# One spare tensor of 32 bytes ahead of the overlaid memory

## The diff under test

A tensor `small("spacing", 8)`, 8 words or 32 bytes in each partition, is allotted behind the small tensors of `layers` and ahead of all that `overlay` lays out. Nothing reads or writes it.

```diff
         norm1, norm_2, norm3 = (Norm(nc, ctx, f"norm{n}", mem) for n in (1, 2, 3))
         route = Route(nc, ctx, expert_weight, a["temperature"], a["numbers"])
+
+        small("spacing", 8)
 
         def overlay(prefix, entries):
```

## What the kernel has to compute

```python
x = layernorm(x + pooled_attention(x))     # products with Wq, Wqa, Wk, Wka, Wv; cumulative sums over the sequence
x = layernorm(x + dense_ffn(x))            # dequantised: (silu(x Wg) * (x Wu)) Wd, inner width 2048
x = layernorm(x + lag_attention(x))        # 16 heads of 128: projections, short convolutions, rotation,
                                           # scores of the last 4 positions, gate, norm, output product
x = layernorm(x + experts(x))              # 8 experts of width 512, all computed, weighted by a router
```

## Baseline

| | |
|---|---|
| time, median of 3 | 3249.29 us (3247.24 to 3250.02) |
| the profiled execution | 3245.83 us, its span 3244.0 us |
| PE busy | 3070.1 us (95%), 13984 matmuls |
| DVE, ACT, POOL busy | 1752.0, 1182.7, 1106.9 us |
| granted TensorE clock, mean | 0.974 of full speed |
| 2400 to 2700 us (experts) | PE busy 300.00 us, 1293 matmuls, clock 1.00 |
| chain that ended last | PE 59%, DVE 14%, ACT 7% |

### One profiled run, no edit

One profiled execution on the slowest core, in us unless ns is written; L12 is line 12 of the kernel. 1 busy time (PEld: TensorE's weight loads), 2 busy tenths in 40 slices (PEclk: granted clock), 3 DMA queues, 4 the chain that ended last, 5 costly groups with the idle time before them and its releaser, 6 DMA issues.

```text
span 3244.0 us, 38080 instructions
## 1 busy us (share of the span) xinstructions
PE 3070.1 (95%) x13984; PEld 2485.0 (77%) x13984; DVE 1752.0 (54%) x2654; ACT 1182.7 (36%) x2546; POOL 1106.9 (34%) x742
## 2 busy tenths in 40 slices
PE   6887499999999999999999999889999999999997
PEld 5676388888877888888888888677888888888886
DVE  4566433333368888888888888854222222222225
ACT  4333222111235666666666665521112111121110
POOL 4555223222324344444434444313222322232221
PEclk9888699999999999999999999999999999999999
DMA  3000101000022222222222222211000100001001
GB/s 118 1 1 1 64 20 40 20 20 20 7 84 57 66 57 64 63 74 66 56 66 60 62 66 75 79 47 45 20 20 20 39 20 20 20 20 39 1 1 52
DMA packets 61802, 135.39 MB, mean 42 GB/s; under 512 B 9136, under 2 KB 9520, under 8 KB 60464
## 3 DMA queue, kind: packets, MB, share of 16 engines
q1 hardware_dynamic: 61616, 132.95, 13.4%
HBM read 90.71 MB, written 8.65 MB: 31 GB/s over the span
## 4 chain that ended last, share of the span: by engine, by line
PE 59%; DVE 14%; ACT 7%; issue 6%; POOL 0%; SPq 0%; DMA 0%; DVEq 0%; ACTq 0%; POOLq 0%
PE S L46 5%; PE S L45 5%; PE S L44 5%; PE A L44 5%; PE A L46 5%; PE A L45 5%; DVE lag_c L1606 4%; PE B L44 3%; PE B L45 3%; PE B L46 3%; PE OP L44 3%; PE OP L46 3%; PE OP L45 3%; ACT lag_values L1370 2%; ACT lag_gate L1361 1%
## 5 line engine op out<-in xcount | busy, mean ns | idle before, releaser
L736 POOL TENSOR_TENSOR ffn_in_lo<-ffn_inner,ffn_in_hi 128x512 fp32r<-128x512 f32 x192 | 251.5, 1311 | 1147.0 <-ACT ffn_in_hi L732 1147.0
L732 ACT ACTIVATE ffn_in_hi<-ffn_inner 128x512 fp32r<-128x512 f32 x192 | 121.2, 632 | 581.0 <-DVE ffn_inner L748 374.4
L46 PE MATMUL S<-xT_hi,ffn_w_lo 128*128 128x512 f32 x768 | 304.8, 397 | 0.0
L45 PE MATMUL S<-xT_lo,ffn_w_hi 128*128 128x512 f32 x768 | 304.8, 397 | 0.0
L44 PE MATMUL S<-xT_hi,ffn_w_hi 128*128 128x512 f32 x768 | 304.2, 396 | 0.0
L1606 DVE SCALAR_TENSOR_TENSOR lag_c<-A,lag_conv,lag_c 128x511 f32<-128x511 f32 (+2 forms) x192 | 142.9, 744 | 155.3 <-ACT lag_c L1427 155.2
L44 PE MATMUL A<-xT_hi,lag_w_hi 128*128 128x512 f32 x512 | 215.6, 421 | 8.1 <-DVE lag_c L1606 1.9
L1556 POOL TENSOR_TENSOR lag_r<-lag_c,lag_cos 128x512 f32<-128x512 f32 x64 | 83.0, 1297 | 391.3 <-DVE lag_c L1606 391.3
L44 PE MATMUL B<-xT_hi,lag_w_hi 128*128 128x512 f32 x512 | 209.2, 409 | 2.9 <-DVE lag_c L1606 2.9
L748 DVE TENSOR_TENSOR ffn_inner<-B,ffn_gated 128x512 f32<-128x512 f32 x64 | 44.3, 692 | 301.8 <-PE B L46 294.3
L748 DVE TENSOR_TENSOR ffn_inner<-S,ffn_gated 128x512 f32<-128x512 f32 x64 | 44.3, 692 | 301.6 <-PE S L46 301.1
(11 more groups left out here) (295 smaller groups left out, 8061.0 us busy)
## 6 DMA issues: line engine op xcount, KB each, us to landing
lag_raw<-in_head_weights SPq DMA_DIRECT2D x64, 256.0 KB, 4.6
lag_b_row<-lag_b_scratch SPq DMA_DIRECT2D x64, 256.0 KB, 3.4
lag_rot_q<-lag_r SPq DMA_DIRECT2D x128, 128.0 KB, 2.3
lag_rot_k<-lag_r SPq DMA_DIRECT2D x128, 128.0 KB, 2.4
ffn_raw<-in_expert_gate SPq DMA_DIRECT2D x16, 512.0 KB, 3.7
ffn_raw<-in_expert_up SPq DMA_DIRECT2D x16, 512.0 KB, 4.6
ffn_raw<-in_expert_down SPq DMA_DIRECT2D x16, 512.0 KB, 5.4
x_tok<-in_x SPq DMA_DIRECT2D x4, 1024.0 KB, 5.4
```

The source lines that it names most:

```text
L45: pe.matmul(out, lh, rl, start=False, stop=False)
L46: done = pe.matmul(out, ll, rh, start=False, stop=last and k == n - 1)
L732: act.activation(self.in_hi[t % 2][:, f, :], self.inner[f], ACT.Copy).then_inc(self.s_hhi, 1)
L736: pool.tensor_tensor(self.in_lo[t % 2][:, f, :], self.inner[f], f32(self.in_hi[t % 2][:, f, :]), ALU.subtract).then_inc(self.s_hlo, 1)
```

## A guess before measuring

TensorE was taken as the bound; 35 us (gate and up), some 4 us (first down products) and 16 us (lag projections) made 55 us, 3249 - 55 = 3194 us, with a range of 3178 to 3252.

## On the chip

Change in run time: -0.35%.

The kernel with the change takes 3236.55 us (median of 6, 3235.48 to 3239.27); the kernel before took 3247.93 us beside it (3247.24 to 3250.02). The ratio is 0.9965, with an interval of 0.9952 to 0.9978: 11.4 us faster, a fifth of what was forecast. The profiled execution took 3238.64 us, its span is 3236.9 us.

The account below looks back on a forecast made before the run.

Parts of the forecast that it names:

- PE bounds it, and starts of tensors set its pace: Whole kernel: TensorE bounds it (busy 397.50 of 400 us in the lag layer); moving every overlaid start 32 bytes changes matmul pace.
- Unlike places of the two operands cost about 7.5 ns: Matmuls with xT on 64 and weights 32 bytes off take 397 ns, those with like offsets 389.
- The doubt that xT could be slow for a reason of its own: xT is the only moving operand of all slow matmuls; if slow for another reason, 3249 us; within 0.2% given 0.30.
- The 3 ns by which the first down products ran late: First two down products after gate and up run 3 ns late; counted as some 4 us more gain.
- The change makes all offsets equal: Moving overlaid starts by 32 bytes should make moving and stationary offsets alike, saving 55 us in all.
- the 39 forecast: Gated layers: 35 us from 4608 gate and up products, some 4 us from the first two down products after them.
- The lag layer: 3072 lag projections would save 23 us, 16 of them kept, since VectorE is 85% busy and some PE time is waits.
- The rival, a slower time: Moving read and weight load collide on shared 64; down products lose 7.5 ns, gate and up stay: 3272 us; slower 0.05.
- One reading of places was too wide: Claimed x_tok, ident, xT and all tiles of the pooled attention start at multiples of 64 bytes.

## Looking back

### Why the prediction was right and wrong

**The cause of the outcome.** The change made the kernel 11.4 us faster because it moved the weights from 160 to 128 bytes past xT's place within 256 bytes. A matmul with xT moving and weights stationary went from 234.4 to 233.3 ns on average. That places 9.3 us of the 11.4 in the traces: 7.7 us in the gated layers, 1.6 us in the lag layer. A multiple of 64 has no part in it: with xT and the weights both 32 bytes off a multiple of 64, but 128 bytes apart, the kernel took 3236.68 us, against 3236.55 with the change and 3248.61 before.

**PE bounds it, and starts of tensors set its pace: right.** No instruction was added, PE stayed busy for 300.00 of 300 us, and it started 1299 matmuls in them instead of 1293. Moving tensors alone moved the time.

**Unlike places of the two operands cost about 7.5 ns: right for the places of the kernel before.** With the distance made zero by a spare tensor of 160 bytes, all 72 matmuls of a unit (the work of a gated layer on 256 inner columns and one sequence) ran at 226.7 ns, the 48 with xT 7.7 ns faster than before. The doubt that xT could be slow for a reason of its own is settled with it: xT had not moved. The 3 ns by which the first down products ran late, which the prediction had counted in, went as well.

**"The change makes all offsets equal": this step failed.** The prediction compared the starts by the remainder to 64 alone. The three groups in the profile fit it, written as (place of the moving, of the stationary operand): pool (0, 0) and down product (32, 32) at 389 ns, the gate and up products with xT (0, 32) at 397. They fit 256 and 512 as well: pool (192, 192), down (32, 32), xT (192, 32). By 64 the change goes from unlike to alike; by 256 it goes from 160 to 128, and at 128 a matmul still takes 233.3 ns. The gated layers gave 7.7 us instead of the 39 forecast, and 11.4 us came in all where the prediction added up 55. The forecast's 39 us were there to be had: 96 units times 16.727 - 16.320 us are 39.1 us, with 160 spare bytes in place of 32.

**The lag layer was mis-sized too.** It was to give 16 of 23 us. With the change it gave 1.6; even with the distance at zero it gave 4.9, while the wait of its products into bank A for VectorE's convolution grew from 0.5 to 13.0 us. VectorE was busy for 85% of that stretch, and the prediction took a part off for it, which was too little. The share of busy time understates such a bound: what counts is the chain that must end before a product may write that bank, and in it VectorE itself waited 141.5 us for ScalarE. Some 6 us of what the layer did not give stay open.

**The rival, a slower time** because two operands on a shared multiple of 64 would collide, did not come: the later half of the down products in the gated layers (1152 matmuls, behind the late ones) kept 389 ns in every kernel, with both operands on a multiple of 64 or both off it.

One reading of places was too wide, without a part in the outcome: a few small tensors of the pooled attention do not start at multiples of 64; the operands of its products do.

The Trainium skill, "SBUF — State Buffer", section "Who interferes with whom", gives TensorE two read ports, one for the moving operand and one for the weight loads, "independent", and says that TensorE and ScalarE never wait on anyone. The runs here do not bear out the first point as far as pace goes: the same stream of loads and matmuls ran at 234.4, 233.3, 228.9 or 226.7 ns, with nothing changed but where the two operands start. The measurement decides. No run shows which part of the chip waits for which, or whether the ports themselves are at work in it.

### What to carry to other kernels

Where matmuls of one shape run at two paces in one profile, compare the addresses of their moving and stationary operands, taken from the built program, by their distance within several powers of two, before you believe the first one that fits. A spare tensor that makes the distance zero cost nothing here and gave 44.6 us (1.4%); two that only aligned both to 64 gave a quarter of it (distance 128) and a little over half (distance 64). And in a stage where another engine is busy for 85%, count on little of what TensorE saves: look at what must end before its next product may start.

### What the runs showed of the hardware

- The pace of fp32r matmuls of 512 columns, each with a load of 128 columns, depends on the distance of the two operands' starts within 256 bytes: 226.7 ns at 0 (also at 256 within 512), 228.9 at 64, 233.3 at 128, 234.4 at 160. These are the only distances that ran; the curve between them, and other types and sizes, are open.
- The absolute places did not matter: at distance zero 226.7 ns were reached 192 bytes past a multiple of 256 (pool, and everything with 160 spare bytes), and 32, 64, 96 and 128 bytes past one (down products of the other kernels).
- The pace is a fixed pattern, not noise. At distance 128 the starts stand 238 and 229 ns apart in turn, at 64 they go 232, 226, 229, at 160 they repeat after eight: 232, 237, 238, 231, 234, 235, 233, 232. It takes some matmuls to fade: with the distance at 160 the down products, whose own distance is zero, reached 226.7 ns only after nine, with 128 after three, with 64 after ten, and with 0 they had it from the first. That is why the first down products seemed slow in the profile before.
- Worked out in periods of the full clock of 2.4 GHz (the granted clock was 1.00), a matmul of 512 columns took 544 periods at distance 0 and 560 at distance 128, 16 more.
